# Four edits behind the last logits of a vision block with routed experts

## The chip, the cores and the metric

The kernel runs on one core of a Trainium2 chip, in fp32 with a few bf16 helpers. TensorE multiplies matrices, VectorE and ScalarE (ACT) work on elements, GpSimd (POOL) does small element work and issues indirect transfers, SyncE (SP) issues most of the other transfers. The metric is the device time of one execution in microseconds; lower is better.

## The reference

64 images of 3x96x96 are cut into 36 patches each, projected to 256 columns, and a class token and positions are added (2,368 tokens). One attention block with a gated unit follows, and then a layer of experts on the normalised rows:

```python
def _ffn(x, wi, bi, wo, bo):
    return jax.nn.selu(x @ wi + bi) @ wo + bo
xf = x.reshape(-1, Hh)
gate_logits = _ffn(xf, gate_wi, gate_bi, gate_wo, gate_bo)      # 256 logits per token
topv, topi = jax.lax.top_k(gate_logits, K)                      # K = 2
topv = topv / jnp.sum(topv, axis=-1, keepdims=True)
onehot = (topi[..., None] == jnp.arange(E)).astype(x.dtype)     # E = 8 experts
w = jnp.einsum('nk,nke->ne', topv, onehot)
h = jax.nn.selu(jnp.einsum('nh,ehf->enf', xf, exp_wi) + exp_bi[:, None, :])
out_e = jnp.einsum('enf,efh->enh', h, exp_wo) + exp_bo[:, None, :]
out = jnp.einsum('enh,ne->nh', out_e, w)                        # added to the rows
```

Only choices among the first 8 of 256 logits meet an expert, so few tokens do.

## The kernel before

The tokens go through in four groups of 592 (GROUPS; the last is LAST), each as five tiles of 128 rows (the fifth has 80; NT = 5). BATCHES names tiles 0 to 2 and tiles 3 to 4. Every engine has its own program, an order written out by hand; they meet at semaphores. PSUM has eight banks, given out in turn to jobs in TensorE's order (class Banks), and a job waits until its bank was emptied (vacant_for, full_of, read_of).

Routing a group (functions choose, route_picks, route_weights, route_places, mark_slots on VectorE; position and slots on TensorE): each logits tile gives the two largest values and their places; route_picks makes one-hot picks and sel, their sum; position counts, by products with a triangle and with ones, how many earlier tokens picked the same expert (selcum carries the count of the groups before); route_places turns that into slot numbers, 32 slots to an expert; mark_slots writes ten one-hot rows (five tiles, two choices), and slots multiplies them with token numbers. find_rows makes gather_row and add_row of it. For the first three groups this runs beside later work. For the last it stands alone at the end, in the order of last_jobs.

The normalised rows and eight row weights (y) are stored to token_rows in memory (two transfers, 528 and 82.5 KB; ACT issues them for the last group), and GpSimd gathers the rows of all slots from there, four experts (a quad) at a time; it waits first for every row store. The experts (body on each engine, steps in expert_steps) do, for two quads: xT (turn the rows), mid (products with wi, two halves a quad, four experts side by side in 32-row strips), hid (turn them back), bias, the two curve parts on ACT, the min on VectorE, then down (products with wo) and the weighting. pre, ee and el, the buffers of the curve, exist once, in act_area. Last, GpSimd adds the rows to the output by accumulating indirect transfers: per quad one for first and one for second choices, each waiting for the one before. A second pass over further slots exists and is skipped when no expert has over 32 tokens.

The experts' 16 weight matrices of 1 MB come through SP's queue into space that earlier stages leave: experts 0 to 2 when the last projections are done, 3 to 5 after attention, 6 after the last w2, and 7 after the last logits, since its home is hid_area:

```python
full_of(sp, "w2", LAST, NT - 1)
load_wi(6)
load_wo(6)
full_of(sp, "logit", LAST, NT - 1)
load_wi(7)
load_wo(7)
```

## Time and profile before

| | us |
|---|---|
| median of three timed runs | 641.96 (641.47 to 642.8) |
| the profiled execution | 639.95 |
| its span, first to last instruction | 638.2 |
| TensorE busy in it | 567.5 (89%) |
| VectorE, ACT, GpSimd busy | 354.8 (56%), 226.6 (36%), 177.3 (28%) |

The profile is of one execution. Its span leaves out 1.75 us around the first and last instruction. The mean granted clock of TensorE was 0.969 of 2.4 GHz. Busy shares are means over the whole span; the last logits tile leaves TensorE at about 581 us, and what follows has shares of its own.

### The profile page before, as it was taken

To read this page: it belongs to the slowest core of one execution; us is meant where nothing else is said; L and a number is where in the kernel's file an instruction comes from. 1 tells how busy PE (TensorE), PEld (TensorE's weight loads), DVE (VectorE), ACT (ScalarE), POOL (GpSimd) and SP (SyncE) were. 2 spreads that over 40 slices of the span, in tenths; PEclk is the share of its full clock that TensorE was granted. 3 is DMA by queue.
4 is the path that set the end of the run, shared out by engine and by line. 5 is a ranking of instruction groups with operands and counts; after the bars stand their busy time and mean duration, and the time that the engine had idled before them with its cause. 6 is when DMAs were issued, how large, how long until landed. Compare 5 with 4: busy or idle time off the path is not lost. (4 is left out here: it accounts for less than half of the span.)

```text
span 638.2 us, 11622 instructions
## 1 busy us (share of the span) xinstructions
PE 567.5 (89%) x4469; PEld 422.4 (66%) x4469; DVE 354.8 (56%) x949; ACT 226.6 (36%) x537; POOL 177.3 (28%) x229
## 2 busy tenths in 40 slices
PE   3299799999999999999999999999999899895680
PEld 2275487776767778767677787767677678684230
DVE  2126676774467753874586556844876655435130
ACT  2103355223266532231485322412845221630130
POOL 5004554413335303222453032032541300000112
PEclk9999979999999999999999999999999999998686
DMA  9480120000100010120100100102900029504100
GB/s 244 97 285 1 39 76 3 1 2 0 39 2 3 1 39 0 54 62 0 39 3 2 39 1 1 40 1 60 374 2 2 2 91 344 170 1 151 39 3 6
DMA packets 23226, 36.95 MB, mean 58 GB/s; under 512 B 2598, under 2 KB 18696, under 8 KB 23167
## 3 DMA queue, kind: packets, MB, share of 16 engines
q1 hardware_dynamic: 20418, 34.19, 17.3%
q10 hardware_dynamic: 1774, 1.49, 0.8%
q0 software_dynamic: 976, 0.47, 0.5%
q8 instruction: 39, 0.64, 0.4%
q14 instruction: 19, 0.16, 0.1%
HBM read 30.99 MB, written 5.59 MB: 57 GB/s over the span
## 5 line engine op out<-in xcount | busy, mean ns | idle before, releaser
L840 PE MATMUL ps<-a2T,glu_area 128*128 128x296 f32 x352 | 89.3, 414 | 2.8 <-ACT a2T L1019 2.8
L840 PEld LDWEIGHTS ps<-a2T,glu_area 128*128 128x128 f32 x352 | 66.3, 190 | 23.0 <-issue 3.1
L863 PE MATMUL ps<-a2T,gate_area 128*128 128x296 f32 x256 | 72.3, 421 | 2.1 <-ACT a2T L1016 1.9
L873 PE MATMUL ps<-gate_area,hid 128*128 128x256 f32 (+1 forms) x320 | 73.1, 383 | 0.0
L1229 POOL TENSOR_TENSOR mix<-mix,share 128x592 f32<-128x592 f32 x32 | 40.2, 1255 | 102.6 <-DVE share L1430 102.6
L873 PEld LDWEIGHTS ps<-gate_area,hid 128*128 128x128 f32 (+1 forms) x320 | 57.1, 182 | 11.5
L733 PE MATMUL ps<-front,hid 128*128 128x256 f32 (+1 forms) x240 | 56.4, 392 | 0.8 <-issue 0.8
L863 PEld LDWEIGHTS ps<-a2T,gate_area 128*128 128x128 f32 x256 | 45.6, 190 | 17.0 <-issue 5.7
L852 PE MATMUL ps<-glu_area,hid 128*128 128x256 f32 (+1 forms) x240 | 54.4, 379 | 0.0
L733 PEld LDWEIGHTS ps<-front,hid 128*128 128x128 f32 (+1 forms) x240 | 44.4, 188 | 11.2 <-issue 2.5
L852 PEld LDWEIGHTS ps<-glu_area,hid 128*128 128x128 f32 (+1 forms) x240 | 43.2, 182 | 11.6 <-issue 4.5
L1213 POOL TENSOR_TENSOR front<-front 128x512 f32<-128x512 f32 (+1 forms) x20 | 26.5, 1325 | 85.7 <-DVE front L1409 85.7
L1052 ACT ACTIVATE mix<-ps 128x512 f32<-128x512 f32 x64 | 35.1, 604 | 38.2 <-PE ps L798 38.1
L1221 POOL TENSOR_TENSOR mix<-mix,con 128x296 f32<-128x296 f32 x64 | 46.8, 753 | 0.0
L1489 DVE SCALAR_TENSOR_TENSOR hid<-act_area 128x296 f32<-128x296 f32 x64 | 34.9, 545 | 14.4 <-ACT act_area L1089 14.4
L1088 ACT ACTIVATE act_area<-ps,gate_exp_bias 128x296 f32<-128x296 f32 x64 | 32.5, 508 | 25.2 <-PE ps L863 23.9
L743 PE MATMUL ps<-front 128*128 128x512 f32 (+1 forms) x80 | 36.7, 596 | 3.4 <-ACT front L1019 2.9
L1074 ACT ACTIVATE act_area<-ps 128x296 f32<-128x296 f32 x40 | 16.7, 418 | 56.0 <-PE ps L840 56.0
L722 PE MATMUL ps<-con,front 96*128 96x96 f32 x144 | 19.0, 296 | 19.4 <-DVE front L1372 18.9
L1428 DVE TENSOR_REDUCE total<-mix 128x16 f32<-128x592 f32 x32 | 24.6, 770 | 20.5 <-ACT mix L1047 20.1
L1420 DVE TENSOR_REDUCE top<-ps 128x16 f32<-128x592 f32 x32 | 24.3, 760 | 19.4 <-PE ps L787 19.4
L1459 DVE SCALAR_TENSOR_TENSOR act_area<-act_area,ps 128x296 f32<-128x296 f32 (+1 forms) x48 | 21.9, 457 | 23.5 <-PE ps L840 20.0
(187 smaller groups left out, 905.1 us busy)
## 6 DMA issues: line engine op xcount, KB each, us to landing
front<-in_x SPq DMA_DIRECT2D x11, 576.0 KB, 5.2
front<-in_L_ffn_exp_wi SPq DMA_DIRECT2D x3, 1024.0 KB, 9.1
front<-in_L_ffn_exp_wo SPq DMA_DIRECT2D x3, 1024.0 KB, 11.4
mix<-in_L_ffn_exp_wi SPq DMA_DIRECT2D x3, 1024.0 KB, 10.4
mix<-in_L_ffn_exp_wo SPq DMA_DIRECT2D x3, 1024.0 KB, 12.8
glu_area<-in_L_attn_w SPq DMA_DIRECT2D x3, 640.0 KB, 7.1
token_rows<-y SPq DMA_DIRECT2D x3, 528.0 KB, 3.1
gate_area<-in_L_ffn_gate_wi SPq DMA_DIRECT2D x1, 1024.0 KB, 9.5
```

What stands on the lines that cost most here:

```text
L733: mm = pe.matmul(bank("embed", g, t)[0:n, 0:D], patT[:, k, a:a + n], WT[:, k, :], start=(k == 0), stop=(k == PK - 1))
L743: mm = pe.matmul(bank("qk", g, t)[0:n, :], a1T[:, k, a:a + n], wqk_s[:, k, :], start=(k == 0), stop=(k == DM - 1))
L840: mm = pe.matmul(bank(kind, g, i)[:, 0:HALF], w[:, k, :], a2T[:, k, n * HALF:(n + 1) * HALF], start=(k == 0), stop=(k == DM - 1))
L852: mm = pe.matmul(bank("w2", g, t)[0:n, 0:D], gT[:, f, a:a + n], w2_s[:, f, :], start=(f == 0), stop=(f == GLU - 1))
L863: mm = pe.matmul(bank("gate", g, i)[:, 0:HALF], gwi_s[:, k, f * P:(f + 1) * P], yT[:, k, n * HALF:(n + 1) * HALF], start=(k == 0), stop=(k ...
L873: mm = pe.matmul(bank("logit", g, t)[0:n, 0:D], hidT[:, f, a:a + n], gwo_s[:, f, :], start=(f == 0), stop=(f == FT - 1))
L1052: emptied(act.activation(probsT[:, p % 2, r, :], bank("turn", g, 2 * p + r), ACT.Copy), "turn", g, 2 * p + r)
L1088: act.activation(ex[:, i % 3, :], bank("gate", g, i)[:, 0:HALF], ACT.Exp, bias=gate_exp_bias[:, f:f + 1])
L1213: pool.tensor_tensor(qk[0:n, t % QK_RING, :], qk[0:n, t % QK_RING, :], swapped[0:n, t % 2, :], ALU.add).then_inc(qk_ready, 1)
L1221: last = pool.tensor_tensor(kx[:, i % 2, m, :, :], kT[:, m:m + 1, i * 2 * SEQ:(i + 1) * 2 * SEQ].to_broadcast([P, 4, 2 * SEQ]), con[:, C_H ...
L1229: pool.tensor_tensor(probs[:, s % 3, :, 0:SEQ], probs[:, s % 3, :, 0:SEQ], share[:, s % 2, :].rearrange("p (h a) -> p h a", a=1).to_broadc ...
L1489: dve.scalar_tensor_tensor(hidT[:, f, n * HALF:(n + 1) * HALF], ex[:, i % 3, :], LA, lin[:, i % 3, :], ALU.subtract, ALU.min).then_inc(hid ...
```

## The change

Four edits. Tiles 0 to 2 of the last group are routed as a batch of their own, with their pos in front of the last logits tile, and tiles 3 and 4 as a second. The experts' weights get other homes: expert 6 and 7's wi in glu_area, expert 7's wo in gate_area, and expert 6's wo in two halves at the end of mix and in act_area, so that no load but that of the biases (ebo, 8 KB) waits for the logits; each wo is loaded in two halves. The curve has two sets of pre, ee and el, in hid_area; VectorE does the biases two ahead, and copies the fourth mid block in ACT's place. The adds go by choice and then by quad: first choices of both quads without a wait between them, then, when these have landed, second choices of both.

```diff
         [("y", g, 0), ("y", g, 1), ("y", g, 2)] + gates(g, 0, FT) + [("y", g, 3), ("y", g, 4)] + gates(g, FT, 2 * FT)
-        + each_tile("logit", g) + [("pos", g, 0), ("slots", g, 0), ("count", 0, 0)]
+        + [("logit", g, 0), ("logit", g, 1), ("logit", g, 2), ("logit", g, 3), ("pos", g, 0), ("logit", g, 4), ("pos", g, 1), ("slots", g, 0), ("count", 0, 0)]
...
-            + [hid_area[:, i * PIECE:(i + 1) * PIECE] for i in range(2)]
+            + [gate_area.whole[:, 0:PIECE]]
         )
-        ewi = [pieces[2 * e].rearrange("p (k n) -> p k n", k=DM) for e in range(EXPERTS)]
-        ewo = [pieces[2 * e + 1].rearrange("p (f n) -> p f n", f=FT) for e in range(EXPERTS)]
-        ebo = gate_area.whole[0:1, 0:EXPERTS * D].rearrange("p (e n) -> p e n", e=EXPERTS)
+        halves = [a[:, i:i + PIECE // 2] for a, i in ((mix.whole, 6 * PIECE), (act_area.whole, 0))]
+        wi_home = [0, 2, 4, 6, 8, 10, 12, 13]
+        wo_home = {0: 1, 1: 3, 2: 5, 3: 7, 4: 9, 5: 11, 7: 14}
+        ewi = [pieces[i].rearrange("p (k n) -> p k n", k=DM) for i in wi_home]
...
+        ewo = [([pieces[wo_home[e]][:, h * PIECE // 2:(h + 1) * PIECE // 2] for h in range(2)] if e in wo_home else halves) for e in range(EXPERTS)]
+        ewo = [[a.rearrange("p (f n) -> p f n", n=D) for a in pair] for pair in ewo]
+        ebo = gate_area.whole[0:1, PIECE:PIECE + EXPERTS * D].rearrange("p (e n) -> p e n", e=EXPERTS)
...
-        pre, ee, el = (act_area.whole[:, i * 512:(i + 1) * 512] for i in range(3))
+        pre, ee, el = ([a[:, i * 512:(i + 1) * 512] for a in (hid_area[:, 0:1536], hid_area[:, 1536:3072])] for i in range(3))
...
-            def load_wo(e):
-                sp.dma_start(ewo[e], exp_wo[e].rearrange("(f p) n -> p f n", p=P)).then_inc(ew_in[e], 16)
+            def load_wo(e, half=None):
+                w = exp_wo[e].rearrange("(f p) n -> p f n", p=P)
+                for h in range(2) if half is None else (half,):
+                    sp.dma_start(ewo[e][h], w[:, h * FT // 2:(h + 1) * FT // 2, :]).then_inc(ew_in[e], 16)
...
+            load_wo(6, 0)
             full_of(sp, "w2", LAST, NT - 1)
             load_wi(6)
-            load_wo(6)
+            load_wi(7)
+            full_of(sp, "gate", LAST, 2 * FT - 1)
+            load_wo(7)
+            sp.wait_ge(hid_ready, 2 * FT * GROUPS)
+            load_wo(6, 1)
             full_of(sp, "logit", LAST, NT - 1)
-            load_wi(7)
-            load_wo(7)
             sp.dma_start(ebo, exp_bo.rearrange("(a e) n -> a e n", a=1)).then_inc(ebo_in, 16)
...
+            def position(g, b):
+
+                own = BATCHES[b] if g == LAST else range(NT)
+                first, count = own[0], len(own)
+                vacant_for(pe, "pos", g, b)
+                pe.wait_ge(sel_ready, g + b + 1)
+                before = bank("pos", g, b)[:, 0:count * EXPERTS].rearrange("p (t e) -> p t e", e=EXPERTS)
+                pe.matmul(before, tri, sel[:, first:first + count, :], start=True, stop=False, skip_group_check=True)
+                for back in range(1, count):
+                    pe.matmul(before[:, back:count, :], ones[:], sel[:, first:first + count - back, :], start=False, stop=False, skip_group_check=True)
+                filled(pe.matmul(before, ones[:], selcum[:].rearrange("p (a e) -> p a e", a=1).to_broadcast([P, count, EXPERTS]),
+                                 start=False, stop=True, skip_group_check=True), "pos", g, b)
...
-                                    pe.wait_ge(ew_in[SIDE_BY_SIDE * q + j], 32)
+                                    pe.wait_ge(ew_in[SIDE_BY_SIDE * q + j], 48)
...
-                    act.activation(ee, pre, ACT.Exp, bias=con[:, C_LNLA:C_LNLA + 1])
-                    act.activation(el, pre, ACT.Relu, scale=LAMBDA).then_inc(pre_ready, 1)
+                    act.activation(ee[i % 2], pre[i % 2], ACT.Exp, bias=con[:, C_LNLA:C_LNLA + 1])
+                    act.activation(el[i % 2], pre[i % 2], ACT.Relu, scale=LAMBDA).then_inc(pre_ready, 1)
...
                 curve(0)
-                products(3)
                 curve(1)
                 curve(2)
                 curve(3)
...
-                for q in range(QUADS):
-                    read_of(pool, E, "down", q, c=c)
-                    for k in range(2):
-                        at = 2 * q + k
-                        if at:
-                            pool.wait_ge(added[at - 1], PRIMED + 16 * (c + 1))
+
+                for k in range(2):
+                    for q in range(QUADS):
+                        if k == 0:
+                            read_of(pool, E, "down", q, c=c)
+                        elif q == 0:
+                            for first in range(QUADS):
+                                pool.wait_ge(added[2 * first], PRIMED + 16 * (c + 1))
                         alone(pool)
                         pool.indirect_dma_start(out=out, out_offset=bass.IndirectOffsetOnAxis(ap=add_row[:, k, q:q + 1], axis=0),
                                                 in_=ye[:, q, :], in_offset=None, bounds_check=TOKENS - 1, oob_is_err=False,
-                                                compute_op=ALU.add).then_inc(added[at], 16)
-                pool.wait_ge(added[2 * QUADS - 1], PRIMED + 16 * (c + 1))
+                                                compute_op=ALU.add).then_inc(added[2 * q + k], 16)
+                for q in range(QUADS):
+                    pool.wait_ge(added[2 * q + 1], PRIMED + 16 * (c + 1))
...
-            def route_picks():
+            def route_picks(own):
+                at = slice(own[0], own[-1] + 1)
+                n = len(own)
...
-            def route_places(g):
...
+            def route_places(g, b, own):
+                at = slice(own[0], own[-1] + 1)
+                full_of(dve, "pos", g, b)
+                if own[-1] == NT - 1:
+                    dve.wait_ge(weights_ready, g + 1)
...
+                ins = dve.tensor_tensor(selcum[:], selcum[:], selsum[:], ALU.add)
+                if own[-1] == NT - 1:
+                    ins.then_inc(dest_ready, 1)
+                else:
+                    step(ins)
...
-            for t in range(NT):
+            for t in BATCHES[0]:
                 choose(LAST, t)
-            route_picks()
+            route_picks(BATCHES[0])
+            choose(LAST, 3)
+            route_places(LAST, 0, BATCHES[0])
+            mark_slots(LAST, BATCHES[0])
+            choose(LAST, 4)
+            route_picks(BATCHES[1])
             route_weights(LAST)
-            route_places(LAST)
-            mark_slots(LAST, tuple(range(NT)))
+            route_places(LAST, 1, BATCHES[1])
+            mark_slots(LAST, BATCHES[1])
...
-                def hidden_rows(i):
+                def biased_rows(i):
                     q, half = i // 2, i % 2
                     own = SIDE_BY_SIDE * FT
                     full_of(dve, E, "hid", i, c=c)
                     bias = small[:, S_EB + q * own:S_EB + (q + 1) * own].rearrange("p (j f a) -> p f j a", j=SIDE_BY_SIDE, a=1)[:, half * FT // 2:(half + 1) * FT // 2]
-                    emptied(dve.tensor_tensor(pre.rearrange("p (f j n) -> p f j n", j=SIDE_BY_SIDE, n=SLOTS),
+                    emptied(dve.tensor_tensor(pre[i % 2].rearrange("p (f j n) -> p f j n", j=SIDE_BY_SIDE, n=SLOTS),
                                               bank(E, "hid", i).rearrange("p (f j n) -> p f j n", j=SIDE_BY_SIDE, n=SLOTS),
                                               bias.to_broadcast([P, FT // 2, SIDE_BY_SIDE, SLOTS]), ALU.add), E, "hid", i)
+
+                def hidden_rows(i):
+                    q, half = i // 2, i % 2
                     dve.wait_ge(pre_ready, c * 2 * QUADS + i + 1)
-                    dve.scalar_tensor_tensor(ehT[q][:, half * FT // 2:(half + 1) * FT // 2, :].rearrange("p f n -> p (f n)"), ee, LA, el,
+                    dve.scalar_tensor_tensor(ehT[q][:, half * FT // 2:(half + 1) * FT // 2, :].rearrange("p f n -> p (f n)"), ee[i % 2], LA, el[i % 2],
                                              ALU.subtract, ALU.min).then_inc(act_ready, 1)
+
+                def last_products():
+                    i = 2 * QUADS - 1
+                    full_of(dve, E, "mid", i, c=c)
...
-                for i in range(2 * QUADS):
-                    hidden_rows(i)
+                biased_rows(0)
+                biased_rows(1)
+                hidden_rows(0)
+                last_products()
+                hidden_rows(1)
+                biased_rows(2)
+                biased_rows(3)
+                hidden_rows(2)
+                hidden_rows(3)
```

## Rows read from the trace of the kernel before

**Rows 1.** Busy us of each engine by stretches (instructions), granted clock, DMA share, GB/s.
```profile
590.00:600.00 10.00, 4.19 (x38) 2.14 (x42) 2.11 (x15) 0.77 (x2) 2.12 (x2) 0.50 0.23 73
600.00:610.00 10.00, 9.31 (x76) 3.25 (x68) 1.99 (x3) 4.46 (x8) 0.00 (x0) 0.92 0.01 2
610.00:620.00 10.00, 8.77 (x124) 4.37 (x128) 3.76 (x6) 2.89 (x5) 1.27 (x1) 0.83 0.01 2
```

**Rows 2.** Timeline from the last logits: start, us, engine, line, operation, [idle before].
```profile
564.04 17.43 PE L873 MATMUL ps<-gate_area,hid 128*128 128x256 f32 x80
...
581.51 0.42 DVE L1494 TENSOR_TENSOR logits<-ps,gbo_s 80x256 f32<-80x256 f32 x1 [2.03 <-PE ps L873]
...
582.95 0.18 DVE L1502 CAST idxf<-i 128x10 f32<-128x10 uint32 x1
...
583.64 0.20 DVE L1511 TENSOR_TENSOR sel<-pick 128x40 f32<-128x40 f32 x1
...
586.26 0.30 DVE L1527 TENSOR_TENSOR part<-pick,ps 128x40 f32<-128x40 f32 x2 [1.76 <-PE ps L883]
...
587.52 2.45 DVE L1544 TENSOR_SCALAR attnT<-con,slot_id 128x256 bf16<-128x256 f32 x9
...
591.81 0.16 DVE L1561 TENSOR_TENSOR gather_row<-slot_token 128x2 uint32<-128x2 f32 x1
```

**Rows 3.** Timeline of TensorE where an earlier group's pos runs.
```profile
398.33 0.31 PE L880 MATMUL ps<-sel,con 128*128 128x40 f32 x2
...
399.59 1.74 PE L840 MATMUL ps<-a2T,glu_area 128*128 128x296 f32 x6
```

**Rows 4.** DMA issues: queue, count, KB each, median us from issue to landing.
```profile
hid<-in_L_ffn_exp_wo SPq DMA_DIRECT2D x1, 1024.0 KB, 8.6
...
token_rows<-y SPq DMA_DIRECT2D x3, 82.5 KB, 3.0
...
token_rows<-y ACTq DMA_DIRECT2D x1, 82.5 KB, 7.3
```

**Rows 5.** Timeline of GpSimd after the last routing.
```profile
593.22 1.14 POOL L1315 DMA_INDIRECT u_odd<-token_rows,gather_row  x1 [46.10 <-DMA token_rows<-y]
594.67 0.98 POOL L1315 DMA_INDIRECT u_odd<-token_rows,gather_row  x1 [0.30 <-issue]
618.73 1.64 POOL L1325 DMA_INDIRECT out<-y,add_row  x1 [23.08 <-issue]
622.78 1.57 POOL L1325 DMA_INDIRECT out<-y,add_row  x1 [2.42 <-DMA out<-y,add_row]
628.16 1.55 POOL L1325 DMA_INDIRECT out<-y,add_row  x1 [3.81 <-issue]
632.21 1.55 POOL L1325 DMA_INDIRECT out<-y,add_row  x1 [2.49 <-DMA out<-y,add_row]
```

**Rows 6.** Timeline of the experts, engines mixed.
```profile
598.17 1.07 PE L987 MATMUL ps<-front,y 128*32 128x512 f32 x3
...
605.84 0.69 DVE L1749 TENSOR_TENSOR act_area<-ps,small 128x512 f32<-128x512 f32 x1 [8.02 <-PE ps L993]
...
607.84 0.69 DVE L1753 SCALAR_TENSOR_TENSOR a2T<-act_area 128x512 f32<-128x512 f32 x1 [1.31 <-ACT act_area L1170]
...
608.90 0.63 PE L993 MATMUL ps<-con,h_odd 128*128 128x128 f32 x4 [0.22 <-ACT h_odd L1165]
...
611.24 0.63 PE L1001 MATMUL ps<-gate_area,ones 1*32 1x256 f32 x8 [1.70 <-issue]
...
617.08 0.63 PE L1001 MATMUL ps<-gate_area,ones 1*32 1x256 f32 x8
...
621.37 0.48 DVE L1760 TENSOR_SCALAR y<-ps,slot_weight 128x256 f32<-128x256 f32 x1 [3.60 <-PE ps L1004]
```

**Rows 7.** An earlier stretch at a lower clock, columns as in rows 1.
```profile
79.00:88.00 9.00, 8.39 (x78) 7.30 (x79) 7.32 (x12) 4.98 (x12) 4.70 (x6) 0.62 0.47 120
```

**Rows 8.** All adds into the output (line 1325): issue to landing.
```profile
DMA to landing us min/median/max: 3.2/3.3/4.5
```

More of the change, by code:

```diff
@@ L874, in logit @@
                 filled(mm, "logit", g, t)
-            def position(g):
-                vacant_for(pe, "pos", g, 0)
-                pe.wait_ge(sel_ready, g + 1)
-                before = bank("pos", g, 0)[:, 0:NT * EXPERTS].rearrange("p (t e) -> p t e", e=EXPERTS)
-                pe.matmul(before, tri, sel[:], start=True, stop=False, skip_group_check=True)
-                for back in range(1, NT):
-                    pe.matmul(before[:, back:NT, :], ones[:], sel[:, 0:NT - back, :], start=False, stop=False, skip_group_check=True)
-                filled(pe.matmul(before, ones[:], selcum[:].rearrange("p (a e) -> p a e", a=1).to_broadcast([P, NT, EXPERTS]),
-                                 start=False, stop=True, skip_group_check=True), "pos", g, 0)
+            def position(g, b):
[9 more added lines that the diff above has]
+                                 start=False, stop=True, skip_group_check=True), "pos", g, b)
             def slots(g):
@@ L935, in do @@
                 elif kind == "pos":
-                    position(g)
+                    position(g, i)
             pe.wait_ge(con_in, 16)
@@ L1004, in body @@
                                 mm = pe.matmul(to[SLOTS * j:SLOTS * (j + 1), 0:D], ehT[i][:, f, SLOTS * j:SLOTS * (j + 1)],
-                                               ewo[SIDE_BY_SIDE * i + j][:, f, :], start=False, stop=(f == FT - 1), skip_group_check=True)
+                                               ewo[SIDE_BY_SIDE * i + j][f // (FT // 2)][:, f % (FT // 2), :], start=False, stop=(f == FT - 1), skip_group_check=True)
                     filled(mm, E, kind, i)
@@ L1520, in route_weights @@
                 dve.tensor_tensor(y[:, :, D:ROW], part[:, 0, :, :], part[:, 1, :, :], ALU.add).then_inc(weights_ready, 1)
-            def route_places(g):
-                full_of(dve, "pos", g, 0)
-                dve.wait_ge(weights_ready, g + 1)
-                before = bank("pos", g, 0)[:, 0:NT * EXPERTS].rearrange("p (t e) -> p t e", e=EXPERTS)
-                for k in range(2):
-                    ins = dve.tensor_tensor(part[:, k, :, :], pick[:, k, :, :], before, ALU.mult)
-                emptied(ins, "pos", g, 0)
-                read_of(dve, "pos", g, 0)
-                step(dve.tensor_reduce(place[:], part[:], AX.X, ALU.add))
-                step(dve.tensor_reduce(selsum[:], sel[:].rearrange("p t e -> p e t"), AX.X, ALU.add))
+            def route_places(g, b, own):
[3 more added lines that the diff above has]
+                    dve.wait_ge(weights_ready, g + 1)
+                before = bank("pos", g, b)[:, 0:len(own) * EXPERTS].rearrange("p (t e) -> p t e", e=EXPERTS)
+                for k in range(2):
+                    ins = dve.tensor_tensor(part[:, k, at, :], pick[:, k, at, :], before, ALU.mult)
+                emptied(ins, "pos", g, b)
+                read_of(dve, "pos", g, b)
+                step(dve.tensor_reduce(place[:, :, at], part[:, :, at, :], AX.X, ALU.add))
+                step(dve.tensor_reduce(selsum[:], sel[:, at, :].rearrange("p t e -> p e t"), AX.X, ALU.add))
@@ L1532, in route_places @@
                 settle()
-                step(dve.tensor_scalar(beyond[:], place[:], float(SLOTS), float(FAR), ALU.is_ge, ALU.mult))
-                step(dve.scalar_tensor_tensor(slot_id[:], idxf[:], float(SLOTS), place[:], ALU.mult, ALU.add))
+                step(dve.tensor_scalar(beyond[:, :, at], place[:, :, at], float(SLOTS), float(FAR), ALU.is_ge, ALU.mult))
+                step(dve.scalar_tensor_tensor(slot_id[:, :, at], idxf[:, :, at], float(SLOTS), place[:, :, at], ALU.mult, ALU.add))
@@ L1535, in route_places @@
                 settle()
-                step(dve.tensor_tensor(slot_id[:], slot_id[:], beyond[:], ALU.add))
-                dve.scalar_tensor_tensor(dest[:, :, g, :], idxf[:], float(TOKENS), place[:], ALU.mult, ALU.add)
-                dve.tensor_tensor(selcum[:], selcum[:], selsum[:], ALU.add).then_inc(dest_ready, 1)
+                step(dve.tensor_tensor(slot_id[:, :, at], slot_id[:, :, at], beyond[:, :, at], ALU.add))
+                dve.scalar_tensor_tensor(dest[:, :, g, at], idxf[:, :, at], float(TOKENS), place[:, :, at], ALU.mult, ALU.add)
@@ L1604, in beside_unit @@
                 if g and i == 2:
-                    route_picks()
+                    route_picks(range(NT))
                 if g and i == 5:
@@ L1610, in beside_unit @@
                 if g and i == 7:
-                    route_places(g - 1)
+                    route_places(g - 1, 0, range(NT))
                 if g and i == 8:
```

14 lines of the change are left out of this document (7 added, 7 removed).

## The prediction

> **What bounds the kernel now.** I read the page's 40 slices first, then busy time by stretches, then the timeline of the last 75 us engine by engine, then DMA issues with their landing times. The slices show TensorE full until about 581 us; the change leaves everything before the last logits as it is. So the question is what the last 57 us (581 to 638.2) hang on. The stretches [rows 1] show that no engine is full there: TensorE is busy 4.19 of 10 us, then 9.31, then 8.77, and runs part of it at half its clock (granted 0.50, 0.92, 0.83). It is one chain of dependent steps: last logits tile, top-2 and places on VectorE, slot marks, two gathers on GpSimd, the experts, four accumulating adds into the output. Every us taken off this chain comes off the end.
>
> **Routing of the last group.** Five logits tiles take 17.43 us on TensorE [rows 2], about 3.5 each, so tile 3 is full near 578.0 and tile 4 near 581.5, where VectorE takes it: choosing lasts to 582.95, the picks to 583.84, when sel is written. The places start at 586.26, the ten marks at 587.52, and gather_row is written at 591.97 [rows 2].
>
> The change puts pos of tiles 0 to 2 in front of logits tile 4. That is four products instead of six, each two instructions here. In an earlier group twelve such instructions moved the following work from 398.33 to 399.59 [rows 3], 0.105 each, so eight delay tile 4 by 0.84. Their input is ready: tile 2 is full near 574.5, and choosing (1.44) and picks (0.89) end at 576.9, before tile 3 does. VectorE then chooses tile 3 to 579.45 and does places of the first batch (1.26, as 586.26 to 587.52) and six marks; nine marks took 2.45 [rows 2], 0.27 each, so six are 1.6. It is done near 582.4, against tile 4 at 582.3: 0.1 more. If this cover failed, each us of overrun would be a us on the chain. Choosing tile 4 thus starts 0.94 later.
>
> After sel, the wait for pos was 2.42 (583.84 to 586.26) with twelve instructions; six are left. Bounds: half of it, 1.2, or, if only the 0.105 pace of [rows 3] is saved, 1.8. The clock is falling there, so I take nearer the first, 1.3: 1.1 saved. Four marks instead of ten: 1.6 saved. Sum: +0.94 - 1.1 - 1.6 = -1.76, gather_row at 590.2.
>
> **The weights that no longer wait.** GpSimd may gather only when the last rows have reached memory. Their second store is issued by ACT's queue at 584.96 and lands after 7.3, at 592.26; the first gather starts 0.96 later, at 593.22 [rows 4, 5]. gather_row was there 0.3 earlier, so the store released it. The same 82.5 KB store lands in 3.0 from SP's queue in earlier groups [rows 4]. What differs is 2 MB of expert 7's weights, issued from 581.50 (the second MB needs 8.6 to land, [rows 4]), in whose midst the store starts. The change loads those when w2, gate and hidden are done, so at the latest about when the logits start at 564.04, and the experts begin at 598.17 [rows 2, 6]: 34 us of TensorE's own work cover them, so I cost them at nothing; without that cover it would be up to the 8.6. Splitting each output weight in two adds issues on SP alone; behind the first of them only the row store of group 2 is queued, which waits for VectorE's row weights anyway. ebo (8 KB) alone still waits for the logits.
>
> The Trainium skill (DMA: Bandwidth & Descriptors, "Issuing engines are not separate DMA queues") says that transfers from any engine's queue end up on the same 16 DMA engines and interleave. By that rule the store is slow because of the weights and not because ACT issues it, and it would land after 3.0; if ACT's queue itself were the reason, 7.3 stays.
>
> I take 3.0 from the nearest row, and 7.3 as the other end. The row weights are written 0.9 later than before, so the store lands near 585.9 + 3.0 = 588.9, before gather_row. Then the gather starts at 590.2 + 0.96 = 591.2, **2.0 earlier**. At the other end it lands at 593.2 and the gather starts 0.9 later than before.
>
> **Two buffer sets in the experts.** Before, one hidden block goes round alone: bias add (0.69), curve (idle of 1.31 on VectorE while ACT works), min (0.69), then the next [rows 6]; two blocks bring down(0) to 611.24. With two sets, bias 1 runs beside curve 0, and curve 1 starts when curve 0 ends. From bias 0 at 605.84: bias to 606.53, curve 0 to 607.84, curve 1 to at most 609.1, min 1 to 609.8, down(0) about 609.85: **1.4 earlier**. The copy of mid 3 moves from ACT to VectorE behind min 0 (608.53); a PSUM copy of 512 columns is taken as the 0.69 of the bias add of that size. It ends near 609.15, so hid 3 starts at 609.2 instead of 608.90 and ends at 609.8: just in time; each us that it is later is a us. Blocks 2 and 3 finish near 613.6, while down(0) still runs.
>
> **TensorE's clock.** down(0) takes 5.84 (611.24 to 617.08), down(1) 4.3 (to 621.37) [rows 6]. The stretch of down(0) has 0.83 granted [rows 1], which is 3.4 us at 1.2 GHz, or 1.7 lost. TensorE had idled 1.7 before it. With the new order hid 3 ends at 609.8, right before down(0), so I let the clock stay at 2.4 GHz: **1.7 earlier**; the other end is 0.
>
> At the other side, mid 0 begins at 598.17 at half clock and gets the full one after about 3.4 us (0.92 in 600 to 610, [rows 1, 6]). Elsewhere, after another pause, half clock lasted 6.8 us though TensorE looked busy (0.62 of 9 us, [rows 7]). If that happened here it would cost half of the extra 3.4, so 1.7; nothing ties the moment to this stage's start, and I take the middle, **0.8 later**.
>
> The Trainium skill (TensorE: Matmul & The Clock Gate, "What's actually happening") calls the slow state the default, released by activity that is watched by a clock of its own, so that the moment varies between runs. By it the start of mid can meet either end, whatever the change does.
>
> **The adds.** Before, four adds wait each for the one before: starts 618.73, 622.78, 628.16, 632.21; landings 3.2 to 4.5 after issue [rows 5, 8]. From down(1)'s rows (621.85) to the end at 638.2 are 16.35. Afterwards the add of quad 0 is long done, and the chain starts at down(1): 0.96 to the issue, 3.3 landing, 0.85 to wake, 1.55 for the first of the next two and 0.31 to the second (the gap of the two gathers, [rows 5]), then the 6.0 that follow 632.21: 12.97. **3.4 earlier**; with a landing of 4.5 it is 2.2. Two accumulating adds in flight at once are not in the trace; two gathers are, issued 1.45 apart. I take no price; the upper bound is one landing, 3.3.
>
> **The sum.** 2.0 + 1.4 + 1.7 - 0.8 + 3.4 = 7.7 us. The profiled execution took 639.95 (span 638.2), so 632.25. The three timed runs have a median of 641.96, 2.0 above it; taking the same off that gives 634.3.
>
> **Rivals.**
> Half clock where I expect the full one: down(0) slows again, or mid waits the 6.8 us of [rows 7]. For it: both happened in this trace. Against: the gap before down(0) shrinks from 1.7. One of them costs 0.9 to 1.7, so 635.2 to 636.0. By the rule of the Trainium skill above (TensorE: Matmul & The Clock Gate) the second is a matter of chance.
> The row store is slow on ACT's queue anyway. Against it: the 8.6 of the weights beside it [rows 4]. The gather then starts 0.9 later and not 2.0 earlier: 637.2.
> The change does not do what it says in the adds: the two last are served one after the other. One more landing of 3.3: 637.6. For it: one queue for both; against: the gathers.
> Slower: the two accumulating adds hold each other up in memory. That decides only if the last landing exceeds 3.2 + 7.7 = 10.9 us, above twice the longest seen (4.5): with 12 it would be 641.96 - 7.7 + 8.8 = 643.1.
>
> **How the numbers follow.** The forecast, with the clock between its ends in mid and full in down(0), has 0.64 (633.4 to 635.2); half clock 0.18; the store 0.06; serial adds 0.06; a mixture that leaves under 1.3 us, 0.04; slower 0.02. A change of 0.2%, 1.3 us, is about what a measurement of this kernel can tell from none. Faster holds all but the last two: 0.94. For the range I take 632.6 (no clock loss in mid, half a us better at the pos wait and the issues) to 637.4, which leaves out serial adds, the slow end and little below.
>
> **What would show it.** In the profile after: six marks before the last logits are chosen and four behind; last rows landing about 3 us after ACT's issue and the first gather released by VectorE and started near 591; down(0) begun 4 us after bias 0 and 4.2 us long at a granted clock of 1.0; three GpSimd starts after down(1), the last two under 2 us apart. Wrong would be: a gather still released by the store, logits tile 4 later than 582.5 or waiting for pos, half clock in down(0), or a last landing over 4.5.

## The result and the profile after

| | before, us | after, us |
|---|---|---|
| median of four timed runs | 641.72 (638.27 to 642.8) | 631.64 (629.77 to 632.82) |
| the profiled execution | 639.95 | 630.75 |
| its span | 638.2 | 628.8 |
| first logits to the end of the span | 74.16 | 65.21 |

The ratio is 0.9849, with an interval of 0.9803 to 0.9896: faster, as forecast. The time lies 2.7 us under the 634.3 of the forecast and 1.0 under the low end of its range.

The timeline of the changed kernel, from the last logits on, shows the chain in its new order.

```profile
563.59 13.98 PE L884 MATMUL ps<-gate_area,hid 128*128 128x256 f32 x64
...
577.40 0.30 PE L894 MATMUL ps<-sel,con 128*128 128x24 f32 x2
...
578.22 3.66 PE L884 MATMUL ps<-gate_area,hid 128*80 128x256 f32 x16
...
580.17 1.67 DVE L1568 TENSOR_SCALAR attnT<-con,slot_id 128x256 bf16<-128x256 f32 x6
...
581.91 0.42 DVE L1510 TENSOR_TENSOR logits<-ps,gbo_s 80x256 f32<-80x256 f32 x1
...
583.98 0.17 DVE L1529 TENSOR_TENSOR sel<-pick 128x16 f32<-128x16 f32 x1
...
585.15 0.25 DVE L1547 TENSOR_TENSOR part<-pick,ps 128x16 f32<-128x16 f32 x2 [0.34 <-PE ps L897]
585.27 0.52 ACTq L611 DMA_DIRECT2D token_rows<-y  x1
...
588.95 0.16 DVE L1585 TENSOR_TENSOR gather_row<-slot_token 128x2 uint32<-128x2 f32 x1
...
590.12 1.14 POOL L1328 DMA_INDIRECT u_odd<-token_rows,gather_row  x1 [43.45 <-DVE gather_row L1585]
...
594.99 1.08 PE L1001 MATMUL ps<-front,y 128*32 128x512 f32 x3
...
601.50 1.09 PE L1007 MATMUL ps<-con,z 128*128 128x128 f32 x8
...
602.20 1.29 DVE L1778 TENSOR_TENSOR hid<-ps,small 128x512 f32<-128x512 f32 x2 [7.55 <-PE ps L1007]
...
604.80 0.68 DVE L1791 COPY h_odd<-ps 128x512 f32<-128x512 f32 x1
...
605.63 0.63 PE L1007 MATMUL ps<-con,h_odd 128*128 128x128 f32 x4 [0.60 <-DVE h_odd L1791]
...
606.19 0.63 PE L1015 MATMUL ps<-gate_area,ones 1*32 1x256 f32 x8
...
608.00 0.69 DVE L1785 SCALAR_TENSOR_TENSOR attnT<-hid 128x512 f32<-128x512 f32 x1 [0.72 <-ACT hid L1184]
...
609.13 0.69 DVE L1785 SCALAR_TENSOR_TENSOR attnT<-hid 128x512 f32<-128x512 f32 x1 [0.44 <-ACT hid L1184]
...
610.35 0.63 PE L1015 MATMUL ps<-gate_area,ones 1*32 1x256 f32 x8
...
612.00 1.63 POOL L1340 DMA_INDIRECT out<-y,add_row  x1 [19.46 <-issue]
...
616.02 1.57 POOL L1340 DMA_INDIRECT out<-y,add_row  x1 [2.39 <-DVE y L1797]
620.88 1.55 POOL L1340 DMA_INDIRECT out<-y,add_row  x1 [3.29 <-issue]
622.74 1.55 POOL L1340 DMA_INDIRECT out<-y,add_row  x1 [0.30 <-issue]
```

pos of the first batch (577.40) stands in front of logits tile 4, six marks run beside that tile, and the first gather is released by VectorE's gather_row, not by the row store [rows 5]. down(0) begins at 606.19, 3.99 after the first bias; the two last adds start 1.86 apart. The DMA issues of the changed kernel from 582 us on (tile, queue, operation, KB each, median us to landing) give the reason for the release. Before, the larger store took 7.1 and the smaller one 7.3 [rows 4]; now they take:

```profile
token_rows<-y ACTq DMA_DIRECT2D x1, 528.0 KB, 3.2
token_rows<-y ACTq DMA_DIRECT2D x1, 82.5 KB, 3.8
```

Busy time by stretches of the changed kernel, columns as in [rows 1]. The third column from the end is the granted clock:

```profile
590.00:600.00 10.00, 6.26 (x40) 1.90 (x44) 0.48 (x3) 1.43 (x4) 2.12 (x2) 0.62 0.10 27
600.00:610.00 10.00, 9.40 (x116) 4.48 (x112) 5.76 (x9) 5.88 (x10) 0.00 (x0) 1.00 0.01 2
```

Of these two stretches only the first still has half clock; down(0) now lies in a stretch at 1.00, where before it had 0.83.

Step by step, the profiled execution before against the one after:

| from, to | before | after | gained | forecast |
|---|---|---|---|---|
| start of the span to first logits (not changed) | 564.04 | 563.59 | 0.45 | 0 |
| first logits to first gather | 29.18 | 26.53 | 2.65 | 2.0 |
| first gather to mid 0 | 4.95 | 4.87 | 0.08 | 0 |
| mid 0 to hid 0 | 6.98 | 6.51 | 0.47 | -0.8 |
| bias 0 to down(0) | 5.40 | 3.99 | 1.41 | 1.4 |
| down(0) to down(1) | 5.84 | 4.16 | 1.68 | 1.7 |
| down(1)'s weighted rows to the end | 16.35 | 13.68 | 2.67 | 3.4 |
| sum | | | 9.4 | 7.7 |

The two steps that are left out did not change: hid 0 to bias 0 (0.69 and 0.70) and down(1) to its weighted rows (4.77 in both). The spans are given to 0.1 us, and so the last step and the sum are good to 0.1.

### The profile page after: what moved, and what is told of

It reads as the page before. It is cut to its first block and busy times, and to the rows that moved or that the text cites. A ratio compares the mean times of both kernels' runs of the same rounds, so it can differ in the third digit from the quotient of the medians.

```text
span 628.8 us, 11650 instructions
## 1 busy us (share of the span) xinstructions
PE 563.8 (90%) x4471; PEld 420.5 (67%) x4471; DVE 356.8 (57%) x965; ACT 225.8 (36%) x536; POOL 177.3 (28%) x229
```

## The experiments

Each table below gives the median, the number of executions in brackets, the ratio to the kernel before on the same chip with its interval, and five stretches of the run's own trace in us: first logits to gather, mid 0 to hid 0, bias 0 to down(0), down(0) to down(1), weighted rows to end. The kernel before had medians of 639.0 to 639.6 in the four sessions of experiments (636.5 to 644.1 over 86 executions): lower than the 641.96 that the forecast started from.

### One part of the change undone

Four kernels, each the changed kernel with one edit taken back. One batch again (VectorE's routing of the last group goes back with it):

```diff
-        + [..., ("logit", g, 3), ("pos", g, 0), ("logit", g, 4), ("pos", g, 1), ...]
+        + each_tile("logit", g) + [("pos", g, 0), ("slots", g, 0), ("count", 0, 0)]
...
-                own = BATCHES[b] if g == LAST else range(NT)
+                own = range(NT)
...
```

> The changed kernel with the last group routed in one batch again; the other three edits stay. Theory 1 (each edit takes its own stretch off one chain, and the forecast only mis-sized two terms): gather_row comes 2.4 us later than in the changed kernel, the row store lands earlier still and stays out of the way, so about 634.0 us (631.64 + 2.4), 0.9885 of the time before. Theory 2 (the batches gain nothing by themselves, since the row store lands at 589.07 in the changed kernel, beside gather_row at 589.11): the first gather would not move and the time stays at 631.6.

2 MB of expert weights behind the logits again (the new homes stay):

```diff
             load_wi(6)
-            load_wi(7)
-            full_of(sp, "gate", LAST, 2 * FT - 1)
-            load_wo(7)
             sp.wait_ge(hid_ready, 2 * FT * GROUPS)
             load_wo(6, 1)
             full_of(sp, "logit", LAST, NT - 1)
+            load_wi(7)
+            load_wo(7)
```

> The changed kernel with expert 7's two weight loads behind the last logits again (2 MB, as before; their homes and everything else stay). If the weights are what made the row store slow, it lands some 7 us after its issue, near 592.5, and the first gather is released by it near 593.5 and not at 590.1: 3.4 us slower, about 635.0. If the store was slow for another reason, the gather stays at 590.1 and the time at 631.6.

One set of curve buffers, with VectorE's and ACT's old order:

```diff
-                    act.activation(ee[i % 2], pre[i % 2], ACT.Exp, ...)
+                    act.activation(ee[0], pre[0], ACT.Exp, ...)
...
                 curve(0)
+                products(3)
                 curve(1)
...
-                biased_rows(0)
-                biased_rows(1)
-                hidden_rows(0)
-                last_products()
...
+                for i in range(2 * QUADS):
+                    biased_rows(i)
+                    hidden_rows(i)
```

> The changed kernel with one set of curve buffers and the order of before in the experts. By the forecast's terms: down(0) begins 1.4 us later after bias 0 (5.4 and not 4.0), and TensorE idles 1.7 us before it. If that pause is what halves the clock in down(0), another 1.7: 634.7 in all. Rival (the fall was a coincidence of this one execution): down(0) stays 4.2 us long and the time is 633.0.

Each add behind the one before:

```diff
-                for k in range(2):
-                    for q in range(QUADS):
...
+                for q in range(QUADS):
+                    read_of(pool, E, "down", q, c=c)
+                    for k in range(2):
+                        at = 2 * q + k
+                        if at:
+                            pool.wait_ge(added[at - 1], PRIMED + 16 * (c + 1))
```

> The changed kernel with the four adds one after the other again. From the last weighted rows to the end took 16.35 us before and 13.74 after. Theory: 16.3 again, so 2.6 slower, about 634.2. Rival (two adds in flight cost each other what the order saves): within 0.6 of 631.6, with landings of 3.2 to 3.3 where the changed kernel's pair had more.

The changed kernel itself, once more on another chip:

> The changed kernel itself, timed again with more runs. Theory 3 (the change takes about 7.5 us off the mean, and the first comparison met favourable moments of TensorE's clock and of the stretch before the logits): ratio 0.988, about 7.5 us below the kernel before. Theory 1 in its first form (the forecast's terms were too small, and the gain is some 10 us): ratio 0.985 again. The four kernels with one edit undone came to 0.9923 to 0.9949; less the 2.4 to 3.4 us that each was expected to cost, that points to 0.988. In its profile: from mid 0 to hid 0 anything from 6.5 to 8.0 us, since the full clock came 2.4 to 5.5 us after mid 0 began in the six traces so far.

| undone | median | ratio | stretches |
|---|---|---|---|
| batches | 634.26 (6) | 0.9928 (0.9902 to 0.9955) | 28.84, 7.22, 4.00, 4.16, 13.82 |
| early weights | 634.42 (6) | 0.9936 (0.9915 to 0.9957) | 30.03, 6.46, 3.99, 4.16, 13.80 |
| two sets | 635.58 (12) | 0.9949 (0.9924 to 0.9974) | 26.53, 8.00, 5.39, 5.84, 12.87 |
| order of adds | 634.17 (6) | 0.9923 (0.9898 to 0.9948) | 27.16, 8.01, 4.00, 4.16, 16.19 |
| nothing | 633.7 (6) | 0.9869 (0.9828 to 0.991) | 26.52, 7.89, 4.00, 4.16, 14.22 |

Each edit lengthens its own stretch when it is undone: the gather comes 2.3 and 3.5 later, down(0) 1.4 and down(1) 1.7 later, the end 2.5 later. What an edit is worth is read from these stretches. The times show it less well: the four medians lie 2.5 to 3.9 above 631.64, but only 0.5 to 1.9 above the 633.7 of the repeat. Where the weights wait again, the store is what the gather waits for, though gather_row was written at 589.00. Its GpSimd timeline:

```profile
592.88 1.14 POOL L1327 DMA_INDIRECT u_odd<-token_rows,gather_row  x1 [46.95 <-DMA token_rows<-y]
```

and its DMA issues:

```profile
token_rows<-y ACTq DMA_DIRECT2D x1, 82.5 KB, 7.4
```

The changed kernel once more gave 633.7 instead of 631.64 (633.7 is 0.991 of that session's 639.43, the upper end of the interval: six executions are few beside their spread). Its ten executions so far have a mean of 632.34 and a median of 632.68; the 27 of before in the same two sessions 640.02 and 639.55. The ratio of the means is 0.9880.

### One part of the change done alone

The other edits are undone as above; the new homes and the halves of wo stay in all five kernels and were not run by themselves. In the order of the table:

> Only the two batches; the weights of expert 7 wait for the logits, one set of curve buffers, adds one after the other (the weights' new homes and halved loads stay). If the edits add up, gather_row and the gather come 2.4 us earlier than before and the time falls by 2.4 (0.996). If the slow row store hides what the batches gain, the store is issued some 0.4 later than before, lands at about 592.5, and the gather starts at 593 to 593.5: no faster than before (0.9995 to 1.001).

> Only the weights' loads ahead of the logits; one batch, one set of buffers, serial adds. The row store lands within 4 us, and gather_row (as late as before, about 592) releases the gather 1.0 later: 0.3 us earlier than before, so 0.9995 of the time before. If the edits add up by what each cost when it was undone (u2: 3.4), it would be 0.995.

> The two routing edits together (batches, and no weights behind the logits), with one set of buffers and serial adds. Alone each gave 1.0005 and 0.9998. Theory 4 (the row store and gather_row are a pair of which the later one releases the gather, so that only both edits together move it): from the first logits to the first gather 26.5 us as in the changed kernel, where the kernel before had 29.2; 2.7 us faster than before, ratio 0.996. If they add up from what each gave alone: 1.000.

> Only the two sets of curve buffers (and the copy on VectorE). bias 0 to down(0) 4.0 us and not 5.4; down(0) 4.2 long and not 5.8, since TensorE does not pause before it: 3.1 us, ratio 0.995. If the clock falls all the same: 1.4 us, 0.998.

> Only the order of the adds. Before, the second add was issued when the first had landed, at 622.78, with the rows of down(1) ready at 621.85; so its start stays where it is, and behind it two rounds are left where three were: 2.4 to 2.6 us, ratio 0.996.

| alone | median | ratio | stretches |
|---|---|---|---|
| batches | 640.15 (12) | 1.0005 (0.9983 to 1.0027) | 29.87, 6.65, 5.39, 5.79, 15.97 |
| early weights | 639.76 (12) | 0.9998 (0.9973 to 1.0023) | 29.22, 6.82, 5.39, 5.79, 14.60 |
| batches and early weights | 638.44 (12) | 0.9984 (0.996 to 1.0009) | 26.53, 8.00, 5.39, 5.85, 16.11 |
| two sets | 636.08 (12) | 0.9945 (0.9918 to 0.9972) | 29.07, 6.93, 3.99, 4.16, 16.34 |
| order of adds | 637.35 (12) | 0.9969 (0.9942 to 0.9995) | 28.98, 7.11, 5.39, 5.84, 12.80 |

The two routing edits are a pair. The batches alone write gather_row at 590.42, and then the store holds the gather until 594.14 (timeline of that kernel):

```profile
590.26 0.16 DVE L1583 TENSOR_TENSOR gather_row<-slot_token 128x2 uint32<-128x2 f32 x1
594.14 1.14 POOL L1328 DMA_INDIRECT u_odd<-token_rows,gather_row  x1 [46.80 <-DMA token_rows<-y]
```

The early weights alone bring the store in 2.9, and then gather_row, still 1.0 us before the gather, holds it (GpSimd timeline of that kernel):

```profile
592.55 1.14 POOL L1329 DMA_INDIRECT u_odd<-token_rows,gather_row  x1 [46.15 <-DVE gather_row L1584]
```

Only together do they move it, by 2.65. Even so the pair's measured ratio does not exclude 1: in its trace mid 0 to hid 0 took 8.00 against 6.98 in the profile before, which eats 1.0 of the 2.65.

Alone, the two sets took 3.1 us off their two stretches and gave the ratio that was expected of them. The order of the adds alone gave 1.8 us by the medians (639.19 less 637.35) where 2.4 to 2.6 were expected, which its interval includes. Its stretch is 3.5 shorter than in the profile before, but in its trace the second add also landed early, which happened with either order (see the adds below).

### The clock of TensorE

The next kernels give TensorE products that nobody reads, so that it doesn't stop; nothing is left out. In the changed kernel: 5 behind the last logits tile, 5 behind the second pos, 10 behind count.

```diff
+            def keep_busy(n):
+                if n:
+                    read_of(pe, "logit", LAST, 3)
+                for _ in range(n):
+                    pe.matmul(bank("logit", LAST, 3)[:, 0:HOT], ident, con[:, C_HOT:C_HOT + HOT], start=True, stop=True)
...
+            fillers = {("logit", LAST, NT - 1): 5, ("pos", LAST, 1): 5}
             for job in last_jobs()[:-1]:
                 do(*job)
+                keep_busy(fillers.get(job, 0))
...
+            keep_busy(10)
```

> The changed kernel with products nobody reads on TensorE while it would wait: 5 behind the last logits tile, 5 behind the second pos, 10 behind the count, each 128 columns by 256 in fp32 (0.43 us). Theory: the clock stays at 2.4 GHz through the gathers; pos wait 1.0 always, mid 0 to hid 0 then 5.2 to 5.4 us where the traces so far have 6.5 to 8.0; about 2 us faster than the changed kernel in the mean, ratio 0.985. Rival: the products delay pos, slots or the turned rows by up to 0.4 each and the clock's moment is as before: same time or up to 1 us slower than the changed kernel.

The same with the ten behind count alone (fillers empty):

> The changed kernel with the ten unread products behind the count alone. The clock may be at half when they begin (it fell near 587 in the changed kernel). If some 4 us of them bring it up, mid 0 to hid 0 takes 5.3 us again as with all twenty; if the rise comes later, up to 6.5. Pos wait 1.0 or 1.6 as the clock falls. Ratio between that of the changed kernel (0.987) and of all twenty products (0.985).

The first of these and six more in the first group, in a bank that the transposes use later:

```diff
+                    if job == ("score", 0, 1):
+                        keep_busy_early(6)
```

> The changed kernel with the twenty unread products of before and the 6 in the first group's second score step. By theory 5 the clock is full in all of these stretches, and the difference to the kernel before with such products is the change without the clock's moments: gather 1.9 to 2.6 (pos is quick in both), buffers 1.4 and 1.7, adds 2.3, in all 7.3 to 8.0: about 627.5, ratio 0.981. If the change is worth the 9.7 us of the first comparison: 625. Rival: no gain over the twenty products alone (630.9), and the same spread.

The kernel before with products in the same four places (6, 5, 9 and 11, since its pauses are longer):

> The kernel before with products nobody reads on TensorE in four pauses: 6 in the first group's second score step (before the second channel's patches), 5 behind the last logits, 9 behind pos, 11 behind the count. Theory 5 (what differs between executions is mostly the moment of TensorE's clock after these pauses): the first logits begin at or before 562.6, mid 0 to hid 0 takes 5.3, and the executions lie closer together; down(0) still falls to half clock. 639.2 less some 2 in front, 1.7 in mid, 0.7 at pos: about 635, ratio 0.993. Rival (the spread has other causes, such as the transfers at the start): the spread stays and the time is 637 or more.

| products added | median | ratio | stretches |
|---|---|---|---|
| after, three places | 630.94 (6) | 0.9846 (0.9811 to 0.9881) | 26.50, 5.29, 4.00, 4.15, 14.31 |
| after, behind count | 632.55 (6) | 0.988 (0.9845 to 0.9916) | 26.53, 5.29, 4.00, 4.16, 13.87 |
| after, four places | 630.34 (6) | 0.9841 (0.981 to 0.9871) | 26.50, 5.29, 3.99, 4.15, 14.32 |
| before, four places | 637.98 (12) | 0.9972 (0.9943 to 1.0001) | 28.93, 5.28, 5.39, 5.25, 13.95 |

With products in the pauses mid 0 to hid 0 takes 5.28 to 5.29 in all four. Busy time by stretches of the kernel with products in four places:

```profile
590.00:600.00 10.00, 8.83 (x64) 4.57 (x67) 0.87 (x7) 1.96 (x4) 2.12 (x2) 1.00 0.10 29
```

The clock is 1.00 where the changed kernel had 0.62. Where the ten products stood behind count alone, they began at half clock (granted 0.50 from 587 to 593 us) and were late (its TensorE timeline; each product is two instructions):

```profile
587.82 7.31 PE L918 MATMUL ps<-con 128*128 128x256 f32 x20
...
594.97 0.60 PE L999 MATMUL ps<-con,u_odd 128*128 128x128 f32 x4
```

The turning of the gathered rows waited for them, and first gather to mid 0 grew from 4.87 to 6.46. Against the profile after, that loses the 1.2 us by which mid was shorter (5.29 against 6.51); its ratio, 0.988, is no better than the changed kernel's. In the kernels with three and four places, the same ten at full clock cost nothing: first gather to mid 0 took 4.65 and 4.63. In the kernel with four places:

```profile
588.89 4.56 PE L918 MATMUL ps<-con 128*128 128x256 f32 x20
```

The version with four places is the best of the study by its median, 630.34, and has the narrowest spread, 629.62 to 631.8. Its interval overlaps that of the changed kernel, so it is shown to be faster than the kernel before and not than the change. Both kernels with four places missed the times expected of them, 627.5 (630.34 came) and about 635 (637.98 came). Their distance was expected to be 7.3 to 8.0, the change without the clock's moments, and by the medians it is 7.6.

## Why the prediction was right or wrong

The chain, its order and what releases each step came out as forecast, and the ratio that was forecast, 634.3 / 641.96 = 0.9881, lies in the intervals of both measurements of the change. What failed is the last step, "taking the same off that gives 634.3", with a range down to 632.6, and the sizes of three terms ahead of it. The 2.6 us between the unrounded 634.26 and the result have two parts.

- 1.5 us are the terms of the sum. The profiled executions differ by 639.95 - 630.75 = 9.2, not 7.7. Mid 0 to hid 0 was put at -0.8 and gave +0.47, the clock's term and the largest miss (1.27); routing was put at 2.0 and gave 2.65; the adds were put at 3.4 and gave 2.67; and 0.45 came ahead of the first logits, which no edit touches. Small rests, most of them outside the span, make up the 1.5.
- 1.1 us are the base. The forecast took the median of before, 2.0 above its profiled execution, and let this distance stay. For the kernel after it was 0.9, and in the fourteen experiments the median lay anywhere from 1.9 below to 3.9 above the profiled execution. No run shows the 2.0 as a lasting term: it is where one execution happened to fall. The 641.96 itself was high: the later medians, on four other occasions, are 639.0 to 639.6.

The range held only the unknown prices of the steps, but neither part comes from those alone: one execution of the same kernel differs from the next by more than the range's lower arm of 1.7. The changed kernel ran from 628.65 to 635.41, the one before from 636.54 to 644.1. (The two items named for that arm, 0.8 and half a us, make 1.3 and not 1.7.)

Over the ten and the 27 executions above the means differ by 640.02 - 632.34 = 7.7, the very sum of the forecast, and the median of the ten, 632.68, lies just inside the range. That is in part luck, since the routing term was too small and the adds term too large by about the same. With the averages of the traces given below, the terms are 2.65 + 1.41 + 1.68 - 0.80 + 2.40 = 7.3.

**Routing: right, undersized.** 2.65 against 2.0. Tile 4 was chosen 0.4 later than before although all started 0.45 earlier, so 0.85 of delay, as forecast (0.94). The wait for pos was 1.00 (584.15 to 585.15) instead of 1.3, outside the bounds of 1.2 to 1.8, since TensorE was still at full clock there (granted 1.00 from 584 to 585); where it was at half, as in the run with serial adds (0.50 from 585 to 586), it was 1.62. Second places and four marks took 2.21 (585.15 to 587.36) against a forecast of 1.26 + 4 x 0.27 = 2.34; from the marks to gather_row it was as before. So the 0.65 more than forecast are the wait (0.3), places and marks (0.15), the picks (0.1) and tile 4 (0.1).

**The row store: right, and it is the next limit.** It landed in 3.8 instead of 3.0, near 589.07, practically together with gather_row at 589.11. The rival that ACT's queue is slow in itself is out: from the same queue the store took 2.9 with the early weights alone and 7.3 with the batches alone (DMA issues of these two kernels, in this order):

```profile
token_rows<-y ACTq DMA_DIRECT2D x1, 82.5 KB, 2.9
token_rows<-y ACTq DMA_DIRECT2D x1, 82.5 KB, 7.3
```

The Trainium skill (DMA: Bandwidth & Descriptors, "Issuing engines are not separate DMA queues") says that transfers interleave on the same DMA engines whoever issues them; the runs agree, 2.9 to 3.8 without and 7.0 to 7.4 with 2 MB of weights beside the store.

**Two buffer sets: right.** 3.99 from first bias to down(0) against 4.01. VectorE's copy of mid 3 took 0.68, hid 3 ended at 606.26, just in time as forecast. Alone it gains 3.1 us on its two stretches and, by the medians, 3.1 in time (639.19 less 636.08).

**down(0): the price right, the cause incomplete.** 4.15 to 4.16 in every kernel with two sets, as forecast. The forecast put the whole 1.7 down to the clock. The kernel before with products in the pauses shows a second limit right behind it. Its TensorE and VectorE timelines:

```profile
612.63 0.69 DVE L1769 SCALAR_TENSOR_TENSOR attnT<-act_area 128x512 f32<-128x512 f32 x1 [1.31 <-ACT act_area L1186]
...
613.47 0.63 PE L1017 MATMUL ps<-gate_area,ones 1*32 1x256 f32 x8 [1.03 <-DVE attnT L1769]
```

and its busy time by stretches:

```profile
608.00:614.00 6.00, 4.75 (x80) 2.34 (x80) 3.10 (x6) 2.49 (x4) 0.00 (x0) 1.00 0.01 4
```

Here TensorE had the full clock all through down(0), and down(1) still came 5.25 after down(0): it waited 1.03 for the min of hidden block 3, which the single buffer set delays. So keeping the clock up with one set gives 0.6 of the 1.7 (5.84 less 5.25); the other 1.1 comes only if the mins are early too. At half clock the late min hides behind the slow products, which is why the rows of before showed only the clock. With two sets both limits go: the mins of blocks 2 and 3 end at 608.69 and 609.82, before down(1) at 610.35. No trace has two sets and half clock in down(0), so what the early mins alone would give is not shown.

**The clock in mid: right on average, wrong in the recorded profile.** The forecast put mid 0.8 later; the profile after has it 0.47 earlier. That profile was the lucky one. In the five traces with the early gather and no added products, mid 0 to hid 0 took 6.51, 7.89, 8.00, 8.00 and 8.01, on average 7.68; in the seven with the late gather 6.46 to 7.22, on average 6.88. The difference is the 0.8. The full clock came 2.5 us after mid 0 began in the profile after and 5.3 us in the repeat of the same kernel. The Trainium skill (TensorE: Matmul & The Clock Gate, "What's actually happening") says that the moment of release varies between runs, and puts it at 500 ns either way; the traces agree that it varies, but by more, 6.51 to 8.01 us for this stretch among kernels whose order up to there is the same.

**The adds: right in kind, oversized.** 2.67 instead of 3.4 in the profile after; over all traces without added products the serial order takes 15.9 on average (14.60 to 16.35), the new one 13.5 (12.80 to 14.22), 2.4 less. The two adds of a pair start 1.86 apart, as forecast, and the price of two in flight that the rows of before could not show is about nothing: from the last start to the end of the span it was about 6.0 before and is 6.1 now. What was mis-sized is the landing of the add behind down(1)'s rows, taken as 3.3. The landings of the changed kernel's four adds are:

```profile
DMA to landing us min/median/max: 3.0/3.3/4.0
```

The add issued at 616.02 is the one with 4.0, 4.86 from its start to that of the next; in the repeat of the changed kernel it landed after 4.6, 5.45 from start to start:

```profile
DMA to landing us min/median/max: 3.0/3.3/4.6
```

Before, the longest landing, 4.5, stood at the same place (622.78 to 628.16 is 5.38, [rows 5]). The row of the same place would have given the 2.2 that the forecast named as its other end. This add lands late in 12 of the 16 traces (4.86 to 5.54 from start to start) and not in the other four (3.84 to 4.13; those of one set, of the early weights and the adds alone, and of the kernel before with products).

The packet times of the traces show what goes with it. A transfer reports sixteen partial landings, and it has landed with the last. In every trace a 16 KB packet of the queue that the profile calls instruction (code being loaded) starts 2.0 to 2.6 us after this add's issue. Us from the add's issue, in five of the sixteen traces:

| kernel | code packet | 15th landing | 16th landing |
|---|---|---|---|
| before | 2.09 to 3.36 | 3.11 | 4.54 |
| after | 1.97 to 2.85 | 3.14 | 4.02 |
| after, repeated | 2.56 to 3.44 | 3.16 | 4.62 |
| two sets undone | 2.41 to 3.36 | 3.15 | 3.30 |
| early weights alone | 2.62 to 3.60 | 2.96 | 3.01 |

In all 12 late traces fifteen landings are in by 3.3, and the last comes 1.1 to 1.2 us behind the end of the code packet; in the four others all sixteen are in before that packet ends. That reads as one of the sixteen shares of the add waiting behind a code load, or getting ahead of it. Which DMA engine took which packet is not in the traces, and no run moved the code load, so this is read from the times and not tested. Among late traces alone the new order gains 2.3 (16.2 against 13.9).

**The rivals.** Half clock in down(0) happened in no trace with two sets. In mid the forecast's middle means 6.98 + 0.8 = 7.8, and its slow end, the rival, 8.7: four of five traces came near the middle (7.89 to 8.01) and none to the slow end. The store did not stay slow, the last adds were not served one after the other, and no landing came near 10.9.

**What stays open.** The time from the span's start to the first logits, which the change doesn't touch, was 562.6 to 566.2 over the 16 traces. In the two that started latest, 565.59 and 566.18, and only there, the clock was low between 500 and 512 us; busy time by stretches of the repeat of the changed kernel:

```profile
78.00:90.00 12.00, 8.65 (x115) 7.00 (x116) 10.26 (x16) 6.82 (x17) 6.98 (x7) 0.86 0.35 100
500.00:512.00 12.00, 10.05 (x40) 7.04 (x40) 7.60 (x24) 2.69 (x8) 5.66 (x9) 0.86 0.00 0
```

The other traces have 1.00 in 500 to 512. That does not make the clock the cause: in four of the others it was 0.51 from 13 to 41 us, and their logits started at 562.85 to 563.40. Products in the first group's pause raised the first stretch to 1.00 and still the logits started at 564.24. With products in four places the executions of the changed kernel lay closer together (six of them, few for a spread), and those of the kernel before did not (634.12 to 643.5); it was expected of both. The two intervals of the change leave its ratio open between 0.983 and 0.990. Which code is loaded beside the adds is open too.

## What to carry to other kernels

Before costing a chain, ask at each join which two things arrive there and how far apart: the batches alone and the early weights alone gained nothing, and one limit (the half clock in down(0)) hid another (the late min) of nearly the same size. Take a duration from the row at the same place of the chain and not from the median of its kind. A range must hold the spread of single executions on both sides as well as the unknown prices; one profile's distance to a median of three was 2.0 us here, as much as a whole step of the change, and it did not last. The intervals here reach 0.2 to 0.5% to either side, so a change of the 0.2% that the forecast counted on can be missed.

## What the hardware showed that was not expected

TensorE's clock after a pause cost more than the error in any one edit's term (0.7 at most): mid 0 to hid 0 took 5.3 with the clock kept up by products that nobody reads, and 6.5 to 8.0 without. Such products can also cost time: begun at half clock, twenty instructions took 7.31 us instead of 4.56 and held up the work behind them. A pause of 1.70 us before down(0) was followed by half clock in the six kernels with one buffer set and no added products, and not in the one that had them, though its pause was as long; what tells them apart is not settled. And in 12 of 16 traces an add landed 0.7 to 1.4 us later than the usual 3.3, close behind the end of a 16 KB code load.
